# Graph layer with a mixture of experts: record writes without a bound, ten candidate transposes, weight halves on GpSimd, first rows block by block

### What is the reference?

```python
xn = _layernorm(x)                                   # 1250 x 1024
x = x + gnn(xn, edge_weight, W, b, src, dst) + mix(xn, W_qkv, b_qkv)   # 40000 edges; linear attention
x = x + ffn(_layernorm(x), router_weight, pre, gate, post)

def ffn(h):                                          # 8 experts, top 2, DFF 512
    probs = softmax(h @ router_weight.T)
    topk_probs, selected = top_k(probs, 2)           # then normalised to sum 1
    # per expert the candidates are sorted by weight; the best 391 keep a slot
    slot = rank_of_candidate_within_its_expert
    keep = slot < 391
    expert_inputs[selected * 391 + slot] = h[token]  # gathered rows
    pre, gate = expert_inputs @ pre.T, expert_inputs @ gate.T
    expert_out = (pre * silu(gate)) @ post.T
    out[token] += expert_out * kept_weight
```

### What does the change do?

Four parts. The record writes lose their bounds check. The three candidate vectors of a block lie side by side (at columns 0, 32 and 64) and are transposed in one instruction, ten in place of thirty; they are copied out in three parts per PSUM area, ScalarE taking areas 0 and 2 and VectorE area 1. The low halves of the first expert's first weights are made on GpSimd, and VectorE waits for them before it makes those of the second. The first expert's rows are transposed block by block as each of the four gathers lands (own semaphores), over all eight PSUM areas; the two areas that the routing used last come after a wait for its last read.

```diff
--- before.py
+++ after.py
@@ -54,6 +54,7 @@
 FC = DFF // 128
 CAP = 391
 CAPR = CAP + 1
+FIRST = [2, 4, 0, 1, 3, 5, 6, 7]
 CA = CAPR // 4
 EPS = 1.1920929e-07
 LNEPS = 1e-05
@@ -225,9 +226,9 @@
         gt2 = at(SL + 20480, [TT, 2, D], F32, "gt2")
 
         h2t = at(SL + 28672, [128, HC, TT], F32, "h2t")
-        RW = 40
-        vo = at(A, [TT, 3 * NT, RW], FR, "vo")
-        vot = at(A + 4800, [RW, 3 * NT, TT], FR, "vot")
+        RW = 2 * NX
+        vo = at(A, [TT, NT, 64 + RW], FR, "vo")
+        vot = at(A + 4800, [RW, 3, NT, TT], FR, "vot")
         hits = at(A + 19808, [TT, 2, T + TT], BF16, "hits")
         o = CST + 10080
         small = {}
@@ -365,6 +366,8 @@
         found_mm = sem("found_mm")
         place_in = sem("place_in")
         rows_in = sem("rows_in")
+        first_in = [sem(f"first_in{i}") for i in range(4)]
+        weights_at = sem("weights_at")
         etr = sem("etr")
         exh = sem("exh")
         exl = sem("exl")
@@ -395,6 +398,13 @@
                 queue.dma_start(dst[r], src[r]).then_inc(done, 16)
 
         SPOTS = 8 * (2 * NT - 1) - START
+
+        def turned_part(copy, b):
+
+            n = min(4, NT - 4 * b)
+            for q in range(3):
+                ins = copy(vot[:, q, 4 * b:4 * b + n, :].rearrange("p t u -> p (t u)"), P[32 * q:32 * q + RW, b, 0:n * TT])
+            return ins
 
         def groups_at(n, s):
 
@@ -669,19 +679,18 @@
                         act.wait_ge(w_used, e * 24 + (MOE - 24 + 8 * k + s + 1))
                     act.copy(dst[:, s, :], raw[:, s, :]).then_inc(hi_ok, 1)
 
-            def ex_split_hi(e1, chunks=range(HC)):
+            def ex_split_hi(e1, chunks=range(HC), bank=(0, 1) * 4):
                 for h in chunks:
                     act.wait_ge(etr, e1 * 8 + (h + 1))
-                    act.copy(ex_hi[:, h, :], P[:, h % 2, 0:CAPR]).then_inc(exh, 1)
+                    act.copy(ex_hi[:, h, :], P[:, bank[h], 0:CAPR]).then_inc(exh, 1)
 
             act.wait_ge(lg_evac, 1)
             split_moe(0, 0, s0_hi)
-            for k in range(2):
-                act.wait_ge(vo_tr, k + 1)
-                act.copy(vot[:, 8 * k:8 * k + 8, :].rearrange("p (b t) u -> p b (t u)", b=2),
-                         P[0:RW, 2 * k:2 * k + 2, 0:4 * TT]).then_inc(vot_ok, 1)
+            for b in (0, 2):
+                act.wait_ge(vo_tr, b + 1)
+                turned_part(act.copy, b).then_inc(vot_ok, 1)
             split_moe(0, 1, s1_hi)
-            ex_split_hi(0)
+            ex_split_hi(0, bank=FIRST)
             split_moe(0, 2, s2_hi)
 
             def swiglu(e):
@@ -749,7 +758,7 @@
                 pool.wait_ge(place_ok, b + 1)
                 for k in range(b * BC, (b + 1) * BC):
                     pool.indirect_dma_start(out=rec_d, out_offset=bass.IndirectOffsetOnAxis(ap=place_e[:, k:k + 1], axis=0),
-                                            in_=rec_b[:, k, :].bitcast(F32), in_offset=None, bounds_check=128 * NCH - 1,
+                                            in_=rec_b[:, k, :].bitcast(F32), in_offset=None,
                                             oob_is_err=True).then_inc(scat[b % 2], 16)
 
             for c in range(2):
@@ -788,7 +797,7 @@
 
                 for a in range(4):
                     pool.indirect_dma_start(out=rows[:, a, :], out_offset=None, in_=h2_d, in_offset=place(e, a, 0),
-                                            bounds_check=T - 1, oob_is_err=True).then_inc(rows_in, 16)
+                                            bounds_check=T - 1, oob_is_err=True).then_inc(rows_in if e else first_in[a], 16)
 
             def gather_sums(e):
 
@@ -796,6 +805,9 @@
                     pool.indirect_dma_start(out=arow[a][:, :], out_offset=None, in_=out, in_offset=place(e, a, 0),
                                             bounds_check=T - 1, oob_is_err=True).then_inc(acc_in[a], 16)
 
+            for q in range(8):
+                pool.wait_ge(hi_ok, MOE + q + 1)
+                nc.gpsimd.tensor_tensor(s0_lo[:, q, :], raw[:, q, :], s0_hi[:, q, :].bitcast(F32), ALU.subtract).then_inc(lo_ok, 1)
             for c in range(2):
                 pool.wait_ge(x2_st[c], 32 * NT)
             pool.wait_ge(place_in, 1)
@@ -1149,10 +1161,10 @@
                 residual(NT - 2 + c, c, NT - 1 + c, steps)
 
 
-            def ex_split_lo(e1, chunks=range(HC)):
+            def ex_split_lo(e1, chunks=range(HC), bank=(0, 1) * 4):
                 for h in chunks:
                     dve.wait_ge(exh, e1 * 8 + (h + 1))
-                    v.tensor_tensor(ex_lo[:, h, :], P[:, h % 2, 0:CAPR], ex_hi[:, h, :].bitcast(F32), ALU.subtract).then_inc(exl, 1)
+                    v.tensor_tensor(ex_lo[:, h, :], P[:, bank[h], 0:CAPR], ex_hi[:, h, :].bitcast(F32), ALU.subtract).then_inc(exl, 1)
 
             def moe_lo(e, k, hi, lo, slots=range(8)):
                 for q in slots:
@@ -1199,27 +1211,21 @@
             for k, oh in enumerate(("ohe1", "ohe2")):
                 steps.then(v.tensor_tensor(s["cand"][:, :, :], s[oh][:, :, :], per_token(wk[:, k, :]), ALU.mult))
                 steps.then(v.tensor_tensor(s["v"][:, :, :], s["v"][:, :, :], s["cand"][:, :, :], ALU.add))
-            v.tensor_copy(vo[:, 0:NT, 0:NX], s["v"][:, :, :])
+            v.tensor_copy(vo[:, :, 0:NX], s["v"][:, :, :])
             for k, cm in enumerate(("cm1", "cm2")):
                 v.tensor_copy(thr_hi[:, k, :], wk[:, k, :])
                 v.tensor_scalar(ebase[:, k, :], s[cm][:, :], 4.0, 4.0 * NX + 5.0, ALU.mult, ALU.add)
-                for r in (0, RW - NX):
-                    ins = v.tensor_copy(vo[:, NT * (k + 1):NT * (k + 2), r:r + NX], s[("ohe1", "ohe2")[k]][:, :, :])
+                for r in (32 * (k + 1), 32 * (k + 1) + NX):
+                    ins = v.tensor_copy(vo[:, :, r:r + NX], s[("ohe1", "ohe2")[k]][:, :, :])
             steps.then(ins)
             for k in range(2):
                 ins = v.tensor_tensor(thr_lo[:, k, :], wk[:, k, :], thr_hi[:, k, :].bitcast(F32), ALU.subtract)
             steps.then(ins)
             v.tensor_tensor(thr[:, :, :], thr_hi[:, :, :].bitcast(F32), thr_lo[:, :, :].bitcast(F32), ALU.add)
-            v.tensor_tensor(vo[:, 0:NT, RW - NX:], s["v"][:, :, :], vo[:, 0:NT, 0:NX].bitcast(F32), ALU.subtract).then_inc(vo_ok, 1)
+            v.tensor_tensor(vo[:, :, NX:RW], s["v"][:, :, :], vo[:, :, 0:NX].bitcast(F32), ALU.subtract).then_inc(vo_ok, 1)
             steps.then(v.memset(counts[:, :, :, :], 0.0))
-            moe_lo(0, 0, s0_hi, s0_lo)
-            for k in range(2, 4):
-                dve.wait_ge(vo_tr, k + 1)
-                for b in range(2):
-                    at_ = 8 * k + 4 * b
-                    n = min(4, 3 * NT - at_)
-                    ins = v.tensor_copy(vot[:, at_:at_ + n, :].rearrange("p t u -> p (t u)"), P[0:RW, 2 * k + b, 0:n * TT])
-                ins.then_inc(vot_ok, 1)
+            dve.wait_ge(vo_tr, 2)
+            turned_part(v.tensor_copy, 1).then_inc(vot_ok, 1)
 
             def ranked(r):
 
@@ -1289,9 +1295,11 @@
                 ins = v.tensor_tensor(weight_at[:, :, :, f, :], oh_spot[:, :, :, :],
                                       wpart[:, f, :, :, None].broadcast_to([TT, 2, NT, NX * 4]), ALU.mult)
             ins.then_inc(weight_ok, 1)
+            dve.wait_ge(lo_ok, MOE + 8)
             moe_lo(0, 1, s1_hi, s1_lo)
             dve.wait_ge(found_mm, 2)
-            steps.then(v.tensor_reduce(of_p[:, 2, :], P[0:CA, 7, 0:NX * 12].rearrange("p (f s) -> p s f", f=3), X, ALU.add))
+            v.tensor_reduce(of_p[:, 2, :], P[0:CA, 7, 0:NX * 12].rearrange("p (f s) -> p s f", f=3), X, ALU.add).then_inc(weights_at, 1)
+            dve.wait_ge(weights_at, 1)
 
             def swiglu(e, st):
                 for m in range(FC):
@@ -1310,7 +1318,7 @@
                 v.scalar_tensor_tensor(out=total, in0=P[0:CA, 6 + u % 2, :], scalar=w, in1=total,
                                        op0=ALU.mult, op1=ALU.add).then_inc(eo_ok, 1)
 
-            ex_split_lo(0)
+            ex_split_lo(0, bank=FIRST)
             moe_lo(0, 2, s2_hi, s2_lo)
             with dve.Fori(0, NX - 1) as e:
                 swiglu(e, None)
@@ -1571,19 +1579,19 @@
 
             pe.wait_ge(vo_ok, 1)
             pe.wait_ge(lg_evac, 1)
-            for n in range(3 * NT):
-                ins = nc.tensor.transpose(P[0:RW, n // 4, (n % 4) * TT:(n % 4 + 1) * TT], vo[:, n, :].bitcast(F32), ident[0:TT, 0:TT])
-                if n % 8 == 7 or n == 3 * NT - 1:
+            for n in range(NT):
+                ins = nc.tensor.transpose(P[0:64 + RW, n // 4, (n % 4) * TT:(n % 4 + 1) * TT], vo[:, n, :].bitcast(F32), ident[0:TT, 0:TT])
+                if n % 4 == 3 or n == NT - 1:
                     ins.then_inc(vo_tr, 1)
-            pe.wait_ge(vot_ok, 4)
-            every = vot[:, 0:NT, :].rearrange("p t u -> p (t u)")
+            pe.wait_ge(vot_ok, 3)
+            every = vot[:, 0, :, :].rearrange("p t u -> p (t u)")
             for r in range(2 * NT):
                 i, k, c = r // 2, r % 2, r % 2
```

(16 more changed lines are left out.)

### Where does the old version spend its time?

The page is one execution under the profiler, slowest core; times in us unless marked ns, Lnnn a source line. Parts: engine busy times, 40 slices in busy tenths (PEclk is TensorE's granted clock), DMA queues, the critical chain, the costliest instruction groups (busy, mean ns, idle before and its releaser), DMA issues.

```text
span 1547.9 us, 23142 instructions
## 1 busy us (share of the span) xinstructions
PE 1382.7 (89%) x7624; PEld 1150.4 (74%) x7624; DVE 934.9 (60%) x1945; ACT 484.1 (31%) x980; POOL 658.3 (43%) x558
## 2 busy tenths in 40 slices
PE   2789989899989979899899998639999999999996
PEld 1667877688778757677777777329788798898894
DVE  7876566666657069999965543983634625526531
ACT  2352011221112046666632221202423423324320
POOL 1788888888888854444411111021123123023111
PEclk9999999899999989999999998558999999999998
DMA  8202022212212412000023344135657558557521
GB/s 235 57 3 57 3 70 36 47 46 57 57 12 43 120 37 61 15 1 2 1 81 120 126 138 134 55 97 137 209 136 210 147 156 238 142 155 231 143 88 36
DMA packets 68596, 144.70 MB, mean 93 GB/s; under 512 B 19196, under 2 KB 29604, under 8 KB 68517
## 3 DMA queue, kind: packets, MB, share of 16 engines
q1 hardware_dynamic: 43628, 103.51, 21.9%
q0 software_dynamic: 22896, 38.65, 11.6%
q10 hardware_dynamic: 1993, 1.51, 0.4%
HBM read 113.63 MB, written 32.26 MB: 94 GB/s over the span
## 4 chain that ended last, share of the span: by engine, by line
PE 52%; POOL 23%; issue 13%; DVE 7%; ACT 2%; DMA 1%; POOLq 0%; DVEq 0%; SPq 0%
POOL rec_d L751 22%; PE P L1336 14%; PE P L1337 14%; PE P L1338 14%; PE P L1500 6%; PE P L1609 2%; PE P L1555 1%; PE P L1492 1%; DVE adj L1091 1%; DVE hits L1238 1%; PE P L1548 1%; ACT P L588 1%; ACT mvt L582 1%; DMA rows<-h_d,places_tok 1%; POOLq L751 0%
## 5 line engine op out<-in xcount | busy, mean ns | idle before, releaser
L751 POOL DMA_INDIRECT rec_d<-rec_b,place_e x320 | 406.6, 1271 | 133.2 <-issue 133.2
L1336 PE MATMUL P<-s_hi,xt_hi 128*125 128x512 f32 x480 | 204.4, 426 | 22.4 <-DVE s_lo L915 12.2
L1338 PE MATMUL P<-s_hi,xt_lo 128*125 128x512 f32 x480 | 191.4, 399 | 0.0
L1337 PE MATMUL P<-s_lo,xt_hi 128*125 128x512 f32 x480 | 191.0, 398 | 0.0
L813 POOL DMA_INDIRECT out<-arow,places_tok x32 | 41.4, 1293 | 334.6 <-DVE arow L1310 325.7
L1336 PE MATMUL P<-ex_hi,s_hi 128*128 128x392 f32 x512 | 176.8, 345 | 5.2 <-PE P L1338 5.2
L1337 PE MATMUL P<-ex_lo,s_hi 128*128 128x392 f32 x512 | 175.4, 343 | 0.0
L1338 PE MATMUL P<-ex_hi,s_lo 128*128 128x392 f32 x512 | 174.8, 341 | 0.0
L765 POOL TENSOR_TENSOR mvt<-ohd,rl_b 128x252 f32<-128x252 bf16 x104 | 102.7, 987 | 119.2 <-DVE ohd L1065 119.2
L1299 DVE TENSOR_TENSOR gf<-sg,P 128x392 f32<-128x392 f32 x32 | 18.0, 563 | 201.4 <-ACT sg L692 201.4
L1500 PE MATMUL P<-mvt,ohs 128*125 128x128 f32 x832 | 122.9, 293 | 2.9
(11 more groups left out here) (264 smaller groups left out, 2749.1 us busy)
## 6 DMA issues: line engine op xcount, KB each, us to landing
raw<-wmain SPq DMA_DIRECT2D x32, 512.0 KB, 4.9
raw<-wpre SPq DMA_DIRECT2D x32, 512.0 KB, 5.3
raw<-wgate SPq DMA_DIRECT2D x32, 512.0 KB, 4.3
raw<-wpost SPq DMA_DIRECT2D x32, 512.0 KB, 4.7
rec_d<-rec_b,place_e POOLq DMA_INDIRECT x320, 2.6
attn_d<-sa SPq DMA_DIRECT2D x8, 625.0 KB
xin<-x SPq DMA_DIRECT2D x10, 448.0 KB
xt<-x SPq DMA_DIRECT2D x10, 448.0 KB
```

Source lines behind the costliest of these rows:

```text
L751: pool.indirect_dma_start(out=rec_d, out_offset=bass.IndirectOffsetOnAxis(ap=place_e[:, k:k + 1], axis=0), in_=rec_b[:, k, :].bitcast(F32) ...
L1336: mm(out, lh, rh, start=first, stop=False)
L1337: mm(out, lh, rl_, start=False, stop=False)
L1338: return mm(out, ll, rh, start=False, stop=last)
```

### How long did it take before?

| | |
|---|---|
| time, median of 3 runs | 1548.79 us (1548.33 to 1549.52) |
| profiled execution | 1549.62 us, span 1547.9 us |
| busy share of TensorE, VectorE, ScalarE, GpSimd | 89%, 60%, 31%, 43% |
| chain that ended last | TensorE 52%, GpSimd 23% (22% the record writes) |
| granted TensorE clock, mean | 0.951; 0.5 in the slices of the routing |

### Faster or slower?

Run time stayed within half a per cent, down by 0.4%.

The changed kernel took 1541.5 us (median of 6 runs, 1540.77 to 1543.25) against 1548.56 us for the kernel before (median of 6): ratio 0.996, 95% interval 0.9949 to 0.997. The profiled execution has a span of 1539.5 us against 1547.9 us. It is faster by about 7 us, where 15.5 us were forecast.

A forecast was written before the change was run, and what follows sets the result against it. The prediction took three stretches ending in TensorE waits (record writes, routing, first expert) as what the change acts on; 7 + 3.2 + 5, written as about 15.5 us gained, gave 1533 us, range 1525 to 1542.

The forecast's parts named there:

- VectorE beside GpSimd: Routing: GpSimd makes eight low halves in 10 us, long before anybody needs them; 0.5 us allowed for VectorE beside it.
- Routing otherwise: Routing: without VectorE's 4.90 us on low halves, row products start near 978 instead of 981.70 us, 3.7 us gained.
- Record writes: Before the first chunk: dropping 320 moves of 29 ns ends TensorE's 7.07 us wait, about 7 us; chance three in four.
- First expert's rows: First expert: with three blocks turned before, some 2.5 us remain after the last block; 5 us gained.
- The sum: Whole kernel: 7 + 3.2 + 5, written as about 15.5 us gained, to 1533 us.
- a bound that costs nothing: Record writes, alternative case: if the bound was free, the kernel ends near 1540 us; no chance given.
- The higher clock after the first wait: After the first wait, alternative case: if the clock, low there, also stays up, the kernel ends near 1528 us.

### Why was the prediction wrong: the places were right, one new collision was priced at a thirteenth?

The main cause of the measured outcome: the change gained in three places and gave a good part of it back in a fourth, because GpSimd's subtractions held up VectorE's small operations in the routing. With those subtractions started only after VectorE's small operations, and nothing else altered, the kernel took 1536.6 us in place of 1541.5 us, a ratio to before of 0.9925 (0.9912 to 0.9938) in place of 0.996 (0.9949 to 0.997). With the subtractions back on VectorE it took 1539.0 us, 0.9939 (0.9927 to 0.9951).

- **VectorE beside GpSimd (the step that failed).** The prediction allowed 0.5 us for VectorE while GpSimd makes the eight low halves; it was 6.5 us (15.35 against 8.84 us from the logit copy to the last candidate vector). Eight operations with two inputs in SBUF took 0.91 to 1.20 us, 8.4 us in all, where the same take 0.17 to 0.24 us alone, 1.9 us in all; the difference is the 6.5 us. Each began while one of GpSimd's eight subtractions ran and ended within about 0.1 us after its end (964.23 after 964.12 us, for one), so one such operation of VectorE passed for each of GpSimd. GpSimd lost nothing: 9.88 us here, 9.87 us where it ran later. The forecast reasoned only about when GpSimd's results are needed, which is long after they were made, and not about what VectorE does in those 10 us: a chain in which every operation waits for the last and on which everything behind depends. The Trainium skill, "SBUF — State Buffer", section "Who interferes with whom", says that a VectorE instruction with two SBUF inputs contends with a GpSimd instruction that reads SBUF, through a read interface that both share, and that one with at most one SBUF input, outside the modes in which VectorE uses two SBUF ports, doesn't. The traces agree: reductions stayed at 0.24 us, and copies and counts with an operand in PSUM kept their times (2.04 us for three copies, 1.51 us for a count) beside the same subtractions.
- **Routing otherwise (right, 0.6 us short).** Taking 4.9 us of VectorE's work off the path to the row products was to give 3.7 us. The stretch behind the candidate vectors fell from 7.2 to 4.1 us, so 3.1 us; VectorE's three copies, 2.04 us, end it at 979.32 us, and the products start at 979.37 us. With the subtractions out of the way the whole routing stretch gained 3.1 us; in the change as it stands it lost 3.4 us.
- **Record writes (right place, size off).** The prediction took the 29 ns move ahead of each of the 320 writes to be the loading of the bound and to lie in their series: at least 9.3 us, enough to end TensorE's 7.07 us wait. The moves did go with the bound, but they never lay in the series: GpSimd's sequencer ran ahead, its last move began at 526.9 us and the last write at 545.4 us. The pause of 0.30 us between two writes stayed. What fell is the write itself, from 1208 to 1187 ns by the median; all 320 together took 400.9 us in place of 406.6 us, and the last one started 5.8 us sooner, as did the first chunk. With this part alone the kernel took 1543.8 us against 1548.4 us: 4.6 us in place of 7, and by another way than the one forecast. TensorE still waits 3.43 us at the first chunk.
- **First expert's rows (right).** From the last landing to the first product 2.5 us were forecast, as the rows that had landed earlier are transposed by then; it is 2.25 us, after 7.62 us before. The 5 us forecast came as 5.4 us.
- **The sum.** The terms 7, 3.2 and 5 us make 15.2 us, where the prediction wrote 15.5 us. In the two traces: 5.75 us at the logit copy, -3.4 in the routing to the row products and +5.6 from there to the first product of the expert, 7.9 us there; the medians of the runs give 7.1 us. That 1541.5 us lie just inside the range from 1525 to 1542 us, and near the 1540 us that were given for a bound that costs nothing, is luck: the bound did cost something, and the loss was in the routing. The higher clock after the first wait, which was to lead to 1528 us, didn't come: in the 20 us from the first chunk product the granted clock was 0.75 of full speed before and 0.76 after.
- **The sign was in the trace before.** In the chunk stage VectorE makes one-hots from two SBUF tensors while GpSimd multiplies. In the timeline of the kernel before, the first two, begun with GpSimd idle, and the third, which starts under GpSimd's product:

```profile
555.38 0.68 DVE L1065 TENSOR_TENSOR ohd<-iota,rl_b 128x500 bf16<-128x500 f32 x1 [47.38 <-POOL adj L762]
555.98 0.67 DVE L1065 TENSOR_TENSOR ohs<-iota,rl_b 128x500 f32<-128x500 f32 x1
...
556.15 0.97 POOL L765 TENSOR_TENSOR mvt<-ohd,rl_b 128x252 f32<-128x252 bf16 x1 [0.86 <-DVE ohd L1065]
...
556.57 1.09 DVE L1065 TENSOR_TENSOR ohd<-iota,rl_b 128x500 bf16<-128x500 f32 x1
```

The third has the form of the first. It takes 1.09 in place of 0.68 us and ends 0.54 us past the end of GpSimd's product at 557.12 us; the second, begun before the product, kept its 0.67 us. For an operation of 0.68 us that is a loss of 0.4 us; for one of 0.24 us, held up for most of an instruction of 1.2 us, the loss came to three to four times its length.

### What carries over to other kernels?

Before work is moved to GpSimd, look at what VectorE does in those microseconds, not only at when the result is needed: here a chain of short operations with two SBUF inputs advanced by one such operation for each GpSimd instruction that reads SBUF. Put such work beside VectorE operations that read PSUM or have one SBUF input; here a single wait in front of it took the routing stretch from 19.5 to 13.0 us. And before a sequencer's instruction is counted into an engine's series, compare the two start times: a sequencer that runs 18 us ahead of its engine, as here, gives nothing back when one of its moves goes.

### What did the runs show of the hardware?

- Eight GpSimd subtractions of two 128x512 float32 tensors took 9.88 us, 1.23 us each, against 4.91 us for the same eight on VectorE. The Trainium skill, "GPSIMD Engine Reference", section "Engine selection", puts elementwise work with two inputs at about twice VectorE's time; the 2.0 times here agree.
- In the routing, where GpSimd ran first and both read SBUF, the loss was VectorE's alone: its operations grew from 0.24 to as much as 1.20 us, and GpSimd's eight took the same 9.9 us with and without them.
- An indirect write of 125 records without a bounds check is 18 to 21 ns shorter on GpSimd (1190 and 1187 against 1208 ns); the 29 ns move that went with the bound ran ahead on the sequencer, and the 0.30 us pause between two writes is the same without it.
